# Layer 1's attention in order of token halves, with half of the Sinkhorn scaling placed inside its steps

## The diff under test

Layer 1's attention goes by halves: step 0 is group 0 half 0, step 1 group 0 half 1, steps 2 to 8 are groups 1 to 7 of half 0, and steps 9 to 15 are groups 1 to 7 of half 1. So the weights of groups 1 to 7 are loaded and split twice in layer 1. Step 9 (the bridge) ends half 0's attention and makes its norm and mixing logits from centred tiles, with plain 24-column products in place of the split ones. Steps 10 to 15 have half 0's Sinkhorn iterations between VectorE's other instructions: 9 iterations (54 instructions) and a renewal in each of steps 10 to 14, the last 5 in step 15. Behind the attention only half 1 goes through norm, logits and 50 iterations, in two instructions a level, now of two tiles each. The last mixing of tiles 0 to 3 is made by ScalarE and TensorE while VectorE iterates; behind the iterations VectorE mixes tiles 4 and 5, ScalarE 6, GpSimd's products with TensorE 7. In layer 1 the low parts of key and value weights are made by VectorE.

```diff
+BRIDGE, QUIET_STEPS, PER_STEP, LAST_STEP = 9, 5, 9, 5
+HALF0_START, HALF0_ROUND = 5, 6 * PER_STEP + 3
...
+def step_of_layer1(s, like=None):
+    like = s if like is None else like
+    w = 0 if like < 2 else s - 1
+    return Step(s=s, parity=like % 2, h=half_in_layer1(like), h_prev=half_in_layer1(like - 1), h_next=half_in_layer1(like + 1),
+                n=w + L1_SET, n_next=(0 if like < 1 else s) + L1_SET, o=w + GROUPS, o_prev=(0 if like <= 2 else s - 2) + GROUPS,
+                fresh=like != 1, fresh_next=1 <= like < 15, fresh_after=like < 15, new_o=like == 1 or like >= 3)
...
+            load_qk(1, 1)
+            load_v(1, 1)
+            load_qk(2, 2)
+            with sp.Fori(1, GROUPS - 2) as i:
+                load_qk(i + 2, i + 2)
+                load_v(i + 1, i + 1)
+                reload_wo(i, i)
...
+            def bridge_halves(a, st):
+                s, h = st.s, st.parity
+                def queries(i):
+                    project_qk(a, st.h_next, lambda j: bank(h, j), new_set=st.n_next, previous=s * 4 - 4, products=(i,))
+                pe.wait_ge(a["o_split"], s * 4)
+                pe.wait_ge(wo_hi_done, st.o_prev + 1)
+                pe.wait_ge(wo_lo_done, st.o_prev + 1)
+                project_out(a, lambda j: bank(h, j))
+                for i in range(2):
+                    pe.wait_ge(a["o_added"], s * 4 - 4 + i + 1)
+                    queries(i)
+                turn_centred(0)
+                pe.wait_ge(a["vt_out"], s + 1)
+                turn_centred(1)
+                turn_centred(2)
+                pe.wait_ge(zc_out, 3)
+                queries(2)
+                pe.wait_ge(mix_in, 16)
+                pe.wait_ge(a["qk_read"], s * 5 + 6)
+                for t in range(3):
+                    mix_logits(t)
+                pe.wait_ge(a["o_added"], s * 4)
+                queries(3)
+                pe.wait_ge(a["qk_read"], s * 5 + 7)
+                turn_centred(3)
+                mix_logits(3)
+                queries(GH)
...
+                if layer:
+                    pe.wait_ge(wq_hi_done, L1_SET + 16)
+                    pe.wait_ge(wq_lo_done, L1_SET + 16)
+                project_out(a, lambda j: bank(0, j), (0,), last_w)
                 pe.wait_ge(a["o_split"], 8 * GROUPS)
-                project_out(a, lambda j: bank(0, j), (1,))
-                norm_turn(m, (0, 1))
-                project_out(a, lambda j: bank(0, j), (2,))
-                norm_turn(m, (2, 3))
-                project_out(a, lambda j: bank(0, j), (3,))
+                project_out(a, lambda j: bank(0, j), (1,), last_w)
+                if layer:
+                    project_out(a, lambda j: bank(0, j), (2,), last_w)
+                    turn_centred(HT)
+                    turn_centred(HT + 1)
+                    project_out(a, lambda j: bank(0, j), (3,), last_w)
+                    mix_logits(HT)
+                    mix_logits(HT + 1)
+                    for t in (HT + 2, HT + 3):
+                        turn_centred(t)
+                        mix_logits(t)
...
+            def turn_centred(t):
+                pe.wait_ge(zc_ready, t + 1)
+                for c in range(KC):
+                    mm = pe.transpose(zc_bank[t][:, tok(c)], zc_nat(t)[:, tok(c)], ident[:])
+                mm.then_inc(zc_turned, 1)
+            def mix_logits(t):
+                pe.wait_ge(zc_out, t + 1)
+                if t >= HT:
+                    pe.wait_ge(att[1]["o_added"], 8 * GROUPS - HT + t - HT + 1)
+                for c in range(KC):
+                    mm = pe.matmul(mix_bank[t][:, (t % HT) * 24:(t % HT + 1) * 24], zc_t(t)[:, tok(c)], mix_w[:, c, :],
+                                   start=(c == 0), stop=(c == KC - 1))
+                mm.then_inc(mix_ready, 1)
...
-                split_product(mix_bank[h], chunks(wv_hi), chunks(wv_lo), chunks(z_hi, half(h)), chunks(z_lo, half(h)))\
-                    .then_inc(mix_ready, 1)
-                pe.wait_ge(mix_out, h + 1)
-                pe.wait_ge(att[1]["o_added"], 8 * GROUPS - 3 + h)
-                for t in range(HT):
-                    mm = pe.transpose(ring[:, 1 + h, tok(t)], (k, v_t)[h][:, tok(t)], ident[:])
-                mm.then_inc(mix_cols, 1)
...
+            def restart_half0(i):
+                if isinstance(i, int) and i == 0:
+                    act.wait_ge(half0_to_act, 1)
+                    act.activation(K[:, first_half], T[:, first_half], ACT.Exp).then_inc(half0_from_act, 1)
+                    act.activation(fac[:, 1, first_half], red[:, 1, first_half], ACT.Exp).then_inc(half0_from_act, 1)
+                    return
+                act.wait_ge(half0_order, rounds_before(i) - 3)
+                act.activation(fac[:, :, first_half], fac[:, :, first_half], ACT.Ln).then_inc(half0_from_act, 1)
+                act.wait_ge(half0_to_act, i + 1)
+                act.activation(K[:, first_half], T[:, first_half], ACT.Exp).then_inc(half0_from_act, 1)
...
+            refresh(0)
             act.wait_ge(base_ready, TILES)
-            act.activation(x[:, TILES - 1, :], base_bank_of[TILES - 1], ACT.Copy).then_inc(last_base, 1)
+            act.wait_ge(h0_ready, 1)
+            mix_tile(0)
+            mix_tile(1)
+            mixed_out(0)
+            refresh(1)
+            mix_tile(2)
+            mixed_out(1)
+            mix_tile(3)
+            mixed_out(2)
+            mixed_out(3)
             act.wait_ge(h_ready, 1)
-            for i in range(ACT_TILES):
-                tile = DVE_TILES + i
-                if i >= 2:
-                    act.wait_ge(act_sum, i - 1)
-                for j in range(STREAMS):
-                    for n in range(STREAMS):
-                        last = act.activation(mix_term(i, j)[:, tok(n)], wo_raw[:, tile - HT, tok(j)], ACT.Copy,
-                                              scale=K[:, tile, n, j:j + 1])
-                    last.then_inc(act_terms, 1)
-                if i:
-                    mixed_out(i - 1)
-            mixed_out(ACT_TILES - 1)
+            mix_tile(HT)
+            mixed_out(HT)
+            mixed_out(HT + 1)
...
+                        split_lo(wq_raw, wq_hi, wq_lo, wq_hi_done, st.n_next + 2, wq_lo_done)
+                        if not layer_of(a):
+                            split_lo(wk_raw, wk_hi, wk_lo, wk_hi_done, st.n_next + 2, wk_lo_done)
+                    if st.fresh_next and not layer_of(a):
+                        split_lo(wv_raw, wv_hi, wv_lo, wv_hi_done, st.n_next + 1, wv_lo_done)
+                    if st.fresh:
+                        split_lo(wo_raw, wo_hi, wo_lo, wo_hi_done, st.o + 1, wo_lo_done)
...
+            for j in range(STREAMS):
+                pool.tensor_tensor(rot[:, j, :].rearrange("p (i c) -> p i c", c=P),
+                                   streams(POOL_TILE)[:, tok(j)].unsqueeze(1).broadcast_to([P, STREAMS, P]),
+                                   K[:, POOL_TILE, :, j].unsqueeze(2).broadcast_to([P, STREAMS, P]), ALU.mult).then_inc(pool_order, 1)
...
+            def stream_var(t, n):
+                base = (2 * HT + 1) * 6
+                for i in range(t, t + n):
+                    dve.wait_ge(norm_order, base + i + 1)
+                    dve.bn_aggr(mean_var[:, i, :], stats[:, i % HT, :]).then_inc(zc_aggr, 1)
+                dve.wait_ge(root_made, 2)
+                for i in range(t, t + n):
+                    dve.wait_ge(zc_aggr, i + 1)
+                    dve.scalar_tensor_tensor(out=root[:, i, :], in0=root_mul[:], scalar=mean_var[:, i, 1:2],
+                                             in1=root_add[:], op0=ALU.mult, op1=ALU.add).then_inc(root_var, 1)
+            def centre(t):
+                if t >= HT:
+                    dve.wait_ge(wo_lo_done, 2 * GROUPS + 6)
+                elif t >= 3:
+                    dve.wait_ge(mix_ready, t - 2)
+                dve.tensor_scalar(zc_nat(t), x[:, t, :], mean_var[:, t, 0:1], None, ALU.subtract).then_inc(zc_ready, 1)
+            def invert_root(t, n):
+                dve.wait_ge(root_std, t + n)
+                dve.reciprocal(root[:, t:t + n, :], root[:, t:t + n, :]).then_inc(root_inv, 1)
...
+            def make_logits(t):
+                dve.wait_ge(mix_ready, mix_bank_filled[t])
+                dve.wait_ge(root_inv, 1 if t < HT else t - HT + 2)
+                dve.scalar_tensor_tensor(out=logits[:, t, :], in0=mix_bank[t][:, (t % HT) * 24:(t % HT + 1) * 24],
+                                         scalar=root[:, t, 1:2], in1=mix_base_sb[:], op0=ALU.mult, op1=ALU.add).then_inc(mix_order, 1)
...
+            def scale_half0(base, start, count):
+                t, k = T[:, first_half], K[:, first_half]
+                for n in range(start, start + count):
+                    side = n // 3 % 2
+                    dve.wait_ge(half0_order, base + n)
+                    if n % 3 == 0:
+                        over_other = over_cols if side else over_rows
```

(152 more changed lines are left out.)

607 lines of the change are left out of this document (371 added, 236 removed).

## What the kernel has to compute

```python
def sinkhorn_log(logits, num_iters=50, tau=0.1):
    Z = logits / tau
    def step(carry, _):
        u, v = carry
        u = -jax.nn.logsumexp(Z + v[..., None, :], axis=-1)
        v = -jax.nn.logsumexp(Z + u[..., :, None], axis=-2)
        return ((u, v), None)
    ...
    return jnp.exp(Z + u[..., :, None] + v[..., None, :])

def _L1_xattn_ref(query, key, value, position_ids, src_mask, Wq, Wk, Wv, Wo):   # 32 heads, 8 key/value heads of 128
    q = (query @ Wq).reshape(nb, q_len, H, D).transpose(0, 2, 1, 3)
    ...   # k, v alike; rotary embedding on q and k
    scores = jnp.einsum('bhqd,bhkd->bhqk', q, k) / jnp.sqrt(jnp.float32(D))
    scores = jnp.where(mask == 0, jnp.float32(-1000000000.0), scores)
    x = jnp.einsum('bhqk,bhkd->bhqd', jax.nn.softmax(scores, axis=-1), v)
    ...
    return x @ Wo

def _L1_ffn_ref(x, W_res, W_pre, W_post, H_res_base, H_pre_base, H_post_base, gate, W_branch):   # 4 streams of 128
    x_norm = x * jax.lax.rsqrt(jnp.mean(x * x, axis=-1, keepdims=True) + RMS_EPS)
    H_res = sinkhorn_log((x_norm @ W_res.T).reshape(B, T, n, n) + H_res_base)
    H_pre = jax.nn.softmax(x_norm @ W_pre.T + H_pre_base, axis=-1)
    H_post = jax.nn.softmax(x_norm @ W_post.T + H_post_base, axis=-1)
    g = jax.nn.sigmoid(gate)[0]
    H_res = (1.0 - g) * I + g * H_res
    y = jnp.einsum('btnc,btn->btc', x_streams, H_pre) @ W_branch
    x_mixed = jnp.einsum('btij,btjc->btic', H_res, x_streams)
    return (x_mixed + jnp.einsum('btc,btn->btnc', y, H_post)).reshape(B, T, nC)

# x: 16 x 64 x 512 (1024 tokens), f32
x = x + _L0_xattn_ref(_layernorm(x), ctx, ...)
x = x + _L0_ffn_ref(_layernorm(x), ...)
x = x + _L1_xattn_ref(_layernorm(x), ctx, ctx, pos, mask, ...)
x = x + _L1_ffn_ref(_layernorm(x), ...)
```

## Where the time went without the edit

| | us |
|---|---|
| median of 3 | 1230.27 |
| lowest | 1229.26 |
| profiled execution's own time | 1230.01 |
| its span | 1228.2 |
| TensorE busy in the span | 1125.3 (92%) |
| VectorE busy in the span | 748.4 (61%) |
| ScalarE busy in the span | 491.2 (40%) |
| GpSimd busy in the span | 506.1 (41%) |
| chain that ended last: TensorE, VectorE | 84%, 10% |

### Its profile

The page is one execution under the profiler, slowest core; times in us unless marked ns, Lnnn a source line. Parts: engine busy times, 40 slices in busy tenths (PEclk is TensorE's granted clock), DMA queues, the critical chain, the costliest instruction groups (busy, mean ns, idle before and its releaser), DMA issues.

```text
span 1228.2 us, 19437 instructions
## 1 busy us (share of the span) xinstructions
PE 1125.3 (92%) x7016; PEld 888.7 (72%) x7016; DVE 748.4 (61%) x1793; ACT 491.2 (40%) x854; POOL 506.1 (41%) x335
## 2 busy tenths in 40 slices
PE   6999999999999999999989999999999999986404
PEld 5778888788888888787768888888888888775101
DVE  6654545454545454766665665655665656588998
ACT  4533333333333332423554444344444344347105
POOL 4632222222222130432685757575757575600002
PEclk9999999999999999999989999999999999998757
DMA  9120202020202020200220202020101100000001
GB/s 292 35 87 1 86 0 85 0 85 0 85 0 85 0 77 1 70 1 1 86 78 9 78 9 77 9 72 14 55 30 35 50 17 20 3 1 1 0 0 69
DMA packets 44311, 52.34 MB, mean 43 GB/s; under 512 B 6640, under 2 KB 23664, under 8 KB 44272
## 3 DMA queue, kind: packets, MB, share of 16 engines
q1 hardware_dynamic: 43312, 50.76, 12.7%
q0 software_dynamic: 384, 1.05, 0.4%
q10 hardware_dynamic: 576, 0.02, 0.0%
HBM read 49.72 MB, written 2.10 MB: 42 GB/s over the span
## 4 chain that ended last, share of the span: by engine, by line
PE 84%; DVE 10%; POOL 3%; issue 1%; ACT 1%; DMA 1%; DVEq 0%; SPq 0%; ACTq 0%; POOLq 0%
PE ring L415 24%; PE ring L417 24%; PE ring L416 24%; PE scores L500 5%; PE ring L574 4%; DVE rot L1497 2%; DVE rot L1493 2%; DVE rot L1495 2%; PE ring L514 1%; POOL rot L1049 1%; POOL wo_lo L1025 1%; PE scores L434 1%; DMA rot<-in_ctx_t 1%; DVE ring L1538 1%; POOL q L1052 1%
## 5 line engine op out<-in xcount | busy, mean ns | idle before, releaser
L415 PE MATMUL ring<-wo_hi,o_hi 128*128 128x512 f32 x512 | 203.7, 398 | 4.6 <-DVE o_lo L1266 4.0
L415 PE MATMUL ring<-z_hi,wq_hi 128*128 128x512 f32 x512 | 200.5, 392 | 1.9 <-DVE z_lo L1188 1.9
L417 PE MATMUL ring<-wo_hi,o_lo 128*128 128x512 f32 x512 | 200.5, 392 | 0.0
L417 PE MATMUL ring<-z_hi,wq_lo 128*128 128x512 f32 x512 | 200.0, 391 | 0.0
L416 PE MATMUL ring<-z_lo,wq_hi 128*128 128x512 f32 x512 | 199.9, 390 | 0.0
L416 PE MATMUL ring<-wo_lo,o_hi 128*128 128x512 f32 x512 | 199.8, 390 | 0.0
L1206 DVE TENSOR_TENSOR x<-ring,x 128x512 f32<-128x512 f32 x128 | 87.8, 688 | 160.0 <-PE ring L417 158.4
L1066 POOL TENSOR_TENSOR probs<-probs,row_inv_sb 128x512 f32<-128x512 f32 x64 | 65.9, 1051 | 269.8 <-DVE row_inv_sb L1242 269.7
L856 ACT ACTIVATE o_hi<-ring 128x512 fp32r<-128x512 f32 x128 | 66.0, 603 | 234.2 <-PE ring L574 234.2
L1025 POOL TENSOR_TENSOR wo_lo<-wo_raw,wo_hi 128x2048 fp32r<-128x2048 f32 x16 | 73.8, 4612 | 99.0 <-ACT wo_hi L753 99.0
L415 PEld LDWEIGHTS ring<-wo_hi,o_hi 128*128 128x128 f32 x512 | 96.6, 189 | 24.6 <-DVE o_lo L1266 4.4
(11 more groups left out here) (259 smaller groups left out, 2079.6 us busy)
## 6 DMA issues: line engine op xcount, KB each, us to landing
wq_raw<-in_wq SPq DMA_DIRECT2D x16, 1024.0 KB, 7.1
wo_raw<-in_wo SPq DMA_DIRECT2D x16, 1024.0 KB, 5.3
wk_raw<-in_wkv SPq DMA_DIRECT2D x8, 256.0 KB, 5.8
wv_raw<-in_wkv SPq DMA_DIRECT2D x8, 256.0 KB, 2.6
wk_raw<-in_wk SPq DMA_DIRECT2D x8, 256.0 KB, 7.4
wv_raw<-in_wv SPq DMA_DIRECT2D x8, 256.0 KB, 2.6
out_x<-x SPq DMA_DIRECT2D x8, 256.0 KB, 2.2
rot<-in_ctx_t SPq DMA_DIRECT2D x4, 256.0 KB, 5.9
```

What stands on the lines that cost most here:

```text
L415: pe.matmul(dst, hi_a[c], hi_b[c], start=(c == 0), stop=False)
L417: last = pe.matmul(dst, lo_a[c], hi_b[c], start=False, stop=stop and c == n - 1)
```

## Measured

Change in run time: +5.0%.

The changed kernel takes 1292.71 us (median of 4 runs, 1290.37 to 1293.34) against 1230.27 us before, a ratio of 1.0504 with a 95% interval of 1.0484 to 1.0525. One execution of the kernel before took 1475.62 us and is left out of its median, which would be 1230.76 us with it. The changed kernel's profiled execution has a span of 1288.6 us, 60.4 more than before.

The account below looks back on a forecast made before the run. TensorE was taken to bound the steps, VectorE's chain of small dependent instructions the end. Tail 27 us less, steps and bridge 18 more: 9 less, a little more for instructions hidden in waits, 1218 us; range 1196 to 1242.

Parts of the forecast that it names:

- the length of steps 10 to 14: Layer 1's attention: 54 small instructions and two weight parts fill VectorE to 32.6 us a step, adding 12 us in five steps.
- The last step: Step 15, with the last of half 0's iterations: 2 us more.
- The rival: Steps 10 to 14: interleaved VectorE delays softmax and bank releases by 7 us each, GpSimd late too: 1245 us; no own chance.
- The bridge: Step 9: about 4 us more, from TensorE's turning, logits and waiting.
- The tail: Behind the attention, where VectorE's chain of small dependent instructions sets the end: three terms, together 27 us less.
- From the last addition to the first iteration: Tail: 16 us become 7 with one tile centred, turned and multiplied by 24 columns, so 9 less.
- The iterations: Tail, 93.8 us with renewals: halving 64 elements shortens each of 300 levels by perhaps 0.035 us, 10 less.
- The mixing: Tail, 19.8 us to the span's end: two VectorE tiles of about 4.1 us instead of four, 8 less.
- small instructions that fall into waits for TensorE: In the steps: part of the added VectorE work hides in these waits, so a little more gain than 9 us.
- as forecast for GpSimd: In the steps: GpSimd, busy about 19 us of a step, has room for the second splitting of the weights.

## Afterwards

### Why the prediction was wrong

**Main cause.** The change costs 5.0% because VectorE's instructions with two SBUF inputs wait for GpSimd's running instruction, and the change puts 18 of them into each of five steps, and two more that subtract weights, beside GpSimd's 4.6 us weight subtractions. (The five steps are 10 to 14 of layer 1's attention; the bridge is step 9.) A 128x64 multiplication that takes 0.22 us took up to 4.37 us and ended within 0.1 us of GpSimd's instruction; in each of the steps 10 to 14 the multiplications spent about 10 us so. With the multiplications reduced to one SBUF input (which leaves out the factors), and the weight parts back on GpSimd, the kernel took 1235.4 us instead of 1292.7, with the same number of instructions for the iterations. With only GpSimd's long instructions cut in four, it took 1266.6. Of the 57.3 us (52.2 between the two profiled executions), 5.6 are a pause of VectorE at the turn of its loop, which went too, and at most 6.8 the work of the two weight instructions (2 x 0.68 us in five steps); the rest, some 40 to 45 us, is put down to waiting, in the steps and in the bridge, by subtraction. The Trainium skill, page "SBUF — State Buffer", section "Who interferes with whom", states that a VectorE instruction with two SBUF inputs contends with a GpSimd instruction that reads SBUF, and one with a single SBUF input outside the two-port modes does not. This case's traces agree: beside GpSimd's long subtractions a multiplication took up to 4.37 us with two SBUF inputs, its stand-in 0.17 to 0.22 with one, and an addition with one input in PSUM its usual 0.69.

**The step that failed: the length of steps 10 to 14.** The prediction said that 54 small instructions and two weight parts would fill VectorE to 32.6 us a step, and so add 12 us in five steps. They added 56.7. The counting was fair: with the waits gone, and the two weight parts off VectorE, it was busy for 30.0 us in step 11, or 31.4 with the two parts' 1.4, and steps 11 to 14 took 32.2 to 32.5 us each (step 10: 35.0). What was missing is that an instruction's time was taken from stretches where GpSimd was idle: behind the attention a 128x64 instruction ran alone at 0.22 us, and nothing in that row shows what it takes beside another engine. GpSimd was asked only whether it had room itself, and it had: it was busy 23.96 of 42 us. The question to ask was what it does to VectorE meanwhile.

The trace of the kernel before had the answer. VectorE's subtraction of the row maximum from the scores has both inputs in SBUF. Without GpSimd beside it two of them take 1.28 us; in every second step they start while GpSimd makes wo_lo, and take 2.87:

```profile
850.88 1.28 DVE L1233 TENSOR_TENSOR probs<-probs,row_max_sb 128x512 f32<-128x512 f32 x2
...
882.36 2.87 DVE L1233 TENSOR_TENSOR probs<-probs,row_max_sb 128x512 f32<-128x512 f32 x2
```

```profile
879.46 4.62 POOL L1025 TENSOR_TENSOR wo_lo<-wo_raw,wo_hi 128x2048 fp32r<-128x2048 f32 x1 [4.74 <-ACT wo_hi L753]
```

There it cost nothing, as TensorE stayed busy for all of the step.

**The last step was mis-sized too.** 2 us were forecast, 5.1 measured, and mostly not as waiting: to the end of its last addition it took 36.0 us, 37.0 with the waits gone, and 31.6 without the iterations.

**The rival was named too small.** The prediction's way to a slower result was late softmax and bank releases, 7 us a step, with GpSimd late too: 1245 us. Steps 10 to 14 grew by 11.3 us each on average, GpSimd had time to spare, and what TensorE waited for was for the most part not softmax but the value weights' low part, 43.3 us in five waits: it stands near the end of VectorE's work for a step, where its lateness shows.

**The bridge was mis-sized.** 4 us were forecast for step 9, 22.0 were measured. TensorE is busy for 41.5 us of it instead of 31.4, with 48 matmuls more and at a granted clock of 0.91 instead of 1.00; these 10 us were not divided between the two. The other 12.0 us it idles. The longest idle stretch, 5.7 us, ends 0.1 us after VectorE has made the value weights' low part, for which the kernel's value product waits (the profile gives no releaser for this wait); the two-input subtractions for the key and value weights (wk_lo and wv_lo) take 4.82 and 4.97 us instead of 0.68, beside two of GpSimd's:

```profile
920.23 4.82 DVE L1622 TENSOR_TENSOR wk_lo<-wk_raw,wk_hi 128x512 fp32r<-128x512 f32 x1 [1.03 <-ACT wk_hi L912]
924.96 4.97 DVE L1625 TENSOR_TENSOR wv_lo<-wv_raw,wv_hi 128x512 fp32r<-128x512 f32 x1
```

```profile
930.04 0.76 PE L488 MATMUL ring<-ctx_hi,wv_hi 128*128 128x512 f32 x1 [5.68 <-issue]
```

With these parts back on GpSimd that stretch is 1.4 us and the bridge 48.5. The rest of the idle time stays: 3.0 us for the logits, and 1.6 and 1.5 for copies of the turned tiles. The bridge takes 53.5 us without iterations in the steps as well, so its length is no effect of theirs.

**The tail was about right.** 27 us were forecast as gain and 23.6 measured. From the last addition to the first iteration 5.1 us were saved instead of 9. The iterations gave 13.7 instead of 10: two instructions of 32 elements a level shorten it more than expected, 80.1 us for what took 93.8. The mixing gave 4.8 (with what stands right before it) instead of 8: VectorE's two tiles end at 1281.8 us but TensorE's sums for the mixing run to 1285.0, so it was no longer VectorE that set the end. The tail's gain is about what the bridge costs, so even with the waits gone the kernel, at 1235.4 us, was not faster than before.

**The sum itself.** The terms give 9 us less than 1230, 1221 us; the forecast of 1218 took 3 us more off for small instructions that fall into waits for TensorE, without a row for them. The step was read as about 30 us from the count of additions, and was 31.4.

**The order by halves and the doubled loads** cost nothing in the ordinary steps, as forecast for GpSimd: steps 2 to 8 take 31.4 to 31.6 us, as long as before the change, and step 8 has 23.9 us of GpSimd and 84 GB/s of loads in it.

**The clock is a consequence.** In steps 10 to 14 the granted clock was 0.86 to 0.91, and TensorE idled for 7.7 us or more in each; with the one-input stand-ins and the weight parts back on GpSimd it was 1.00 in all five. VectorE was busy for about 40 us of each of these steps, waits included, and its additions kept their 0.69 us or less at the lower clock. So the loss there needs no other cause than the waits, the iterations' own cost (with the waits gone the five steps took 7.0 us more than before the change) and the pause told of at the end.

### What to carry to other kernels

Before moving small work into an engine's idle time, list for each instruction where its inputs lie, and what GpSimd runs at that moment: a two-input SBUF instruction of 0.2 us on VectorE costs what is left of GpSimd's. Its busy share then rises in the profile without work, so compare the mean of one line between a stretch alone and a stretch beside GpSimd. Look for such a pair in the trace you already have. If both must run together, keep GpSimd's instructions short, which gave back 26.1 of some 62 us here; letting one of VectorE's inputs lie in PSUM should also do, going by the additions' 0.69 us, but was not tried for the multiplications.

### What the runs showed of the hardware

A single-input instruction seems to wait too, in the one case seen. In the bridge the centring of a tile (a subtraction of a per-partition scalar, SBUF to SBUF) takes 0.48 us alone and 0.99 us beside GpSimd:

```profile
895.21 0.48 DVE L1413 TENSOR_SCALAR bo_row<-x,mean_var 128x512 f32<-128x512 f32 x1
...
905.07 0.99 DVE L1413 TENSOR_SCALAR cos<-x,mean_var 128x512 f32<-128x512 f32 x1
```

```profile
904.51 1.27 POOL L1236 TENSOR_TENSOR rot<-rot,sin 128x512 f32<-128x512 f32 x1 [1.91 <-ACT rot L930]
```

At 0.48 us for 512 elements it is faster than the 0.69 us of the additions with a PSUM input, and it ended 0.28 us behind GpSimd's. The same section of the Trainium skill's page "SBUF — State Buffer" names the two-port modes as the other case that contends; that this was one is inferred from its speed only.

VectorE also paused once where its loop over steps 11 to 14 turns:

```profile
1063.27 1.31 DVE L1556 STREAM_TRANSPOSE probs<-scores 128x512 f32<-128x512 f32 x2 [5.57 <-issue]
```

The pause, 5.6 to 6.1 us, stands in the three kernels that have both the iterations and the two weight instructions in the loop's body, and in none of those with less in it. Its cause was not tested.
